# Key chunk 1 times the first state ahead of Z's projection on TensorE, and its right side directly behind chunk 0's on VectorE

## Chip, cores and metric

One Trainium2 chip, one of its cores. The metric is the device time of one execution in microseconds, lower is better. The kernel before takes 2731.98 us, the median of three runs.

## What is computed

Eight sequences of 512 tokens and 256 features go through a gated delta-rule attention layer with 16 heads of 128 and then through a three-layer MLP, each with a layer norm ahead of it, one behind it and a residual. The attention's recurrence is, per head and token,

```
M = M * exp(g_t)
Mk = k_t @ M
M = M + outer(k_t, (v_t - Mk) * b_t)
o_t = q_t @ M
```

and around it:

```
qkv = silu(conv4(layernorm(x) @ Wqkv));  z = layernorm(x) @ Wz
q, k = l2norm(q) / sqrt(128), l2norm(k);  beta = sigmoid(xn @ Wb);  g = -exp(A_log) * softplus(xn @ Wa + dt_bias)
out = (o * rsqrt(mean(o*o)) * norm_w * silu(z)) @ Wout
x = x + layernorm(out);  x = x + layernorm(mlp(layernorm(x)))
```

## The kernel before

The work is cut into 128 pairs of a head and a sequence (`PAIRS`), the head outermost. A pair's 512 tokens are four chunks of 128. Inside a chunk the recurrence is solved with the inverse of a 128x128 triangular matrix, which is built for all four chunks together in seven levels (`z_level`, `tx_level`, `mask_level`); from chunk to chunk a state `m` of 128x128 is carried on.

Everything is written by hand: each engine has one loop `for a in range(PAIRS + LAST_STAGE)`, whose body issues the steps of up to five pairs at once, since a pair passes through stages. In turn `a` the projections of Q, K and V belong to pair `a`, Z's projection, V's transposes and the first levels of the inverse to pair `a - 1`, the last levels to `a - 2`, the chunk-to-chunk recurrence to `a - 3`, and the output side (transpose of `o`, gating, output projection) to `a - 4`. The order of the calls in the body is the order of each engine's queue; semaphores join the engines. No planner moves anything.

The steps that this text speaks of, per turn, with the line by which the profile names their instruction:

- TensorE: `turn_v` (L1338, V's four transposes into `tr`), `project(Z)` (L1331, six matmuls of 512 columns into `pj`), `from_state_k(1)` (L1447, key chunk 1 times the state `m[0]`, into slot 0 of the bank `st`; an fp32 product, two passes in the trace), `z_level(4)` (L1399), `turn_o` (L1338, four transposes of `o` into `tr`), `solve(1)` (L1440, inverse times right side, into slot 1 of `st`), `outputs(0)` (L1461), `tx_level(4)` (L1410 and L1413), `z_first` (L1389), `out_project(0)` (L1486).
- VectorE: `mask_level(3)` (L1073), `inverse_norm` (L1023), `decay_b` (L1046, L1047), `state_scale` (L1035, makes `f`), `state(0)` (L1090, copies `m[0]` out of `st`), `rhs(0)` (L1103, right side of chunk 0 of the next pair, out of SBUF alone), `q_norm` (L1029), `decay_qk` (L1055, L1056), `rhs(1)` (L1108, right side of chunk 1, reads slot 0 of `st`), `mask_level(4)` (L1073), `gated` (L1126, makes `yt` from `tr` and the gate).
- GpSimd: `scale_b` (L461), which waits for `f`.

`from_state_k(c)` waits for the state that `state(c - 1)` leaves, `rhs(c)` for `from_state_k(c)`, `solve(c)` for `rhs(c)`. `mask_level(4)` waits for `z_level(4)`, `gated` for `turn_o`, `out_project(0)` for `gated`:

```
def from_state_k(c, p):
        wait_state(pe, m_ready, c - 1, p + 1)
        if c == 1:
            wait(pe, ks_ready, p + 1)
...
def gated(p):
        wait(dve, turned_o, p + 1)
...
def out_project(i, p):
        wait(pe, yt_ready, p + 1)
```

Of the kernel before, what the change touches and what calls it, by code (L numbers as in the profile page):

```python
# [71 lines left out]
def delta_heads(nc, ctx, sem, allocate, w_heads, w_gates, a_log, dt_bias, conv_w, norm_w, w_out, identity, masks,  # L72
# [140 lines left out]
    def wait(eng, s, count):  # L213

        if count > 0:
            eng.wait_ge(s, min(count, PAIRS))

    def wait_chunk(eng, s, c, count):

        if count > 0:  # L220
            eng.wait_ge(s, CH * (min(count, PAIRS) - 1) + c + 1)

    def wait_state(eng, s, c, count):

        if count > 0:
            eng.wait_ge(s, (CH - 1) * (min(count, PAIRS) - 1) + c + 1)
# [6 lines left out]
    def real(p):  # L233
        return 0 <= p < PAIRS

    def of(bufs, p):
        return bufs[p % len(bufs)]

    def chunk(c):
        return slice(P * c, P * c + P)  # L240
# [96 lines left out]
    with nc.Block() as block:  # L337
# [581 lines left out]
        def _(dve):  # L919
# [105 lines left out]
            def q_norm(p):  # L1025
                if real(p):
                    wait(dve, k2_ready, p + 1)
                    wait(dve, oms_ready, p - 3)
                    nc.vector.scalar_tensor_tensor(out=of(q2, p)[:, :], in0=of(k2, p)[:, 1, :], scalar=EPS * P,  # L1029
                                                   in1=of(k2, p)[:, 1, :], op0=ALU.mult, op1=ALU.min).then_inc(q2_ready, 1)  # L1030
# [65 lines left out]
            def rhs(c, p):  # L1096
                if real(p):
                    wait_chunk(dve, w_done, c, p)
                    if c == 0:
                        dve.wait_ge(filled, 6)  # L1100
                        wait(dve, v_tok_ready, p + 1)
                        wait(dve, kn_ready, p + 1)
                        nc.vector.scalar_tensor_tensor(out=r[:, 0, :], in0=of(v_tok, p)[:, 0, :],  # L1103
                                                       scalar=of(kn, p)[:, 0:1], in1=zeros[:, :],
                                                       op0=ALU.mult, op1=ALU.subtract).then_inc(r_ready[0], 1)
                    else:
                        wait_state(dve, km_done, c - 1, p + 1)
                        nc.vector.scalar_tensor_tensor(out=r[:, c, :], in0=of(v_tok, p)[:, c, :],  # L1108
                                                       scalar=of(kn, p)[:, c:c + 1], in1=st[:, 0, :],
                                                       op0=ALU.mult, op1=ALU.subtract).then_inc(r_ready[c], 1)  # L1110
# [93 lines left out]
            for a in range(PAIRS + LAST_STAGE):  # L1204
                convolve(V, 3, a - 1)
                mask_level(3, a - 2)
                inverse_norm(a - 1)
                decay_b(a - 1)
                state_scale(a - 1)
                state(0, a - 3)  # L1210
                rhs(0, a - 2)
                q_norm(a - 1)
                decay_qk(a - 1)
                rhs(1, a - 3)
                mask_level(4, a - 2)
                gated(a - 4)
                out_sums(a - 4)
                mask_first(a - 1)
                mask_level(5, a - 2)
                if a:  # L1220
                    decays(a)
                mask_level(1, a - 1)
                state(1, a - 3)
                mask_level(6, a - 2)
                rhs(2, a - 3)
                convolve(Q, 1, a)
                fill(0, a)
                convolve(Q, 2, a)
                mask_level(2, a - 1)
                convolve(Q, 3, a)  # L1230
                fill(1, a)
                convolve(K, 1, a)
                convolve(K, 2, a)
                state(2, a - 3)
                convolve(K, 3, a)
                fill(2, a)
                residual(a - 2)
                fill(3, a)
                rhs(3, a - 3)
                fill_low(a)  # L1240
                convolve(V, 1, a)
                fill(4, a)
                convolve(V, 2, a)
                fill(5, a)
                norms(a)
                if a == 0:
                    take_beta()
                    decays(a)
# [16 lines left out]
        def _(pe):  # L1265
# [42 lines left out]
            def project(i, p):  # L1308
                if real(p):
                    if i == Q:  # L1310
                        if p < 2:
                            pe.wait_ge(lo_done, KT * NSEQ)
                        else:
                            pe.wait_ge(of(xt_in, p), DMA * (p // 2))
                    if p % NSEQ == 0:
                        pe.wait_ge(w_split, 4 * (p // NSEQ) + i + 1)
                    if i in (Q, K):
                        wait(pe, part_taken[i], p - 3)
                        if i == Q:
                            wait_tap(pe, V, TAPS - 1, p)  # L1320
                        else:
                            wait(pe, gate_ready, p)
                    else:
                        wait_tap(pe, i - V, TAPS - 1, p + 1)
                    n = 0
                    cols = slice(P * i, P * i + P)
                    x_hi, x_lo = of(xt, p)[:, 0, :, :], of(xt, p)[:, 1, :, :]
                    hi, lo = of(w_hi, p // NSEQ), of(w_lo, p // NSEQ)
                    for kt in range(KT):
                        for w, x_ in ((hi, x_hi), (hi, x_lo), (lo, x_hi)):  # L1330
                            last = nc.tensor.matmul(pj[:, i % 2, :], w[:, kt, cols], x_[:, kt, :],  # L1331
                                                    start=(n == 0), stop=(n == 3 * KT - 1))
                            n += 1
                    last.then_inc(proj[i], 1)
# [20 lines left out]
            def turn_v(p):  # L1355
                if real(p):
                    wait(pe, silu[V], p + 1)
                    wait(pe, sums_k, p + 1)
                    wait(pe, k_tok_ready, p + 1)
                    turn(lambda c: vt[:, chunk(c)], turned_v)  # L1360
# [81 lines left out]
            def from_state_k(c, p):  # L1442
                if real(p):
# [3 lines that stand above are left out]
                    nc.tensor.matmul(st[:, 0, :], of(kq, p)[:, 0, chunk(c)], m[c - 1][:, :], start=True,  # L1447
                                     stop=True).then_inc(km_done, 1)
# [133 lines left out]
            for a in range(PAIRS + LAST_STAGE):  # L1582
                outputs(3, a - 4, signal=o_done)
                state_update(0, a - 3)
                tx_level(3, a - 2)
                turn_v(a - 1)
                project(Z, a - 1)
                fill(0, a)
                from_state_k(1, a - 3)
                z_level(4, a - 2)  # L1590
                turn_o(a - 4)
                solve(1, a - 3)
                out_bank_free(a - 3)
                outputs(0, a - 3)
                tx_level(4, a - 2)
                z_first(a - 1)
                out_project(0, a - 4)
                state_update(1, a - 3)
                z_level(1, a - 1)
                z_level(5, a - 2)  # L1600
                out_project(1, a - 4)
                tx_level(5, a - 2)
                project(Q, a)
                fill(1, a)
                z_level(6, a - 2)
                tx_level(1, a - 1)
                from_state_k(2, a - 3)
                project(K, a)
                fill(2, a)
                solve(2, a - 3)  # L1610
                z_level(2, a - 1)
                tx_level(6, a - 2)
                outputs(1, a - 3)
                tx_level(2, a - 1)
                outputs(2, a - 3)
                residual(a - 2)
                state_update(2, a - 3)
                turn_q(a)
                project(V, a)
                fill(3, a)  # L1620
                from_state_k(3, a - 3)
                correction(a - 2)
                turn_k(a)
                solve(3, a - 3)
                grams(a)
                fill(4, a)
                solve(0, a - 2)
                z_level(3, a - 1)
                if a == 0:
                    turn_beta()  # L1630
# [61 lines left out]
```

## Time and profile before

| what | us |
|---|---|
| median of 3 runs (lowest, highest) | 2731.98 (2730.87, 2734.3) |
| the profiled execution's own time | 2731.75 |
| its span | 2730.0 |
| TensorE busy | 2636.8 (97%) |
| VectorE busy | 2244.3 (82%) |
| ScalarE busy | 2248.2 (82%) |
| GpSimd busy | 2019.0 (74%) |

The span runs from the first to the last instruction, and the own time lies 1.75 us over it. Busy shares are means over all stages. TensorE's matmul ends are modelled by the profiler, so that a busy TensorE may hide short waits; where one matters it is read from the chain of waits and from the starts of weight loads. PE stands for TensorE, PEld for its weight loads, DVE for VectorE, ACT for ScalarE and POOL for GpSimd.

### The profile page before, as it was taken

The numbers are of one execution on the slowest core, as the hardware profiler recorded it, in microseconds if no ns is written. First come the engines' busy times: TensorE is split into PE (matmuls) and PEld (weight loads), VectorE is DVE, ScalarE is ACT, GpSimd is POOL, SyncE is SP. The second block draws the span as 40 slices with busy tenths as digits, with TensorE's granted clock in tenths as the row PEclk, the third lists the DMA queues.
The fourth block names the chain that finished last, engine by engine and source line by source line (L and its number), as shares of the span: only waits on it lengthen the run. The fifth ranks groups of instructions, "written<-read, shape, count | busy, mean of one in ns | idle before, by whom it ended". The sixth has DMA issues, their size and how long they took to land.

```text
span 2730.0 us, 71108 instructions
## 1 busy us (share of the span) xinstructions
PE 2636.8 (97%) x23972; PEld 2308.8 (85%) x23972; DVE 2244.3 (82%) x4904; ACT 2248.2 (82%) x7476; POOL 2019.0 (74%) x1823
## 2 busy tenths in 40 slices
PE   5899999999999999999999999999999999987998
PEld 4688888888888888888888888888888888876786
DVE  6788888888888888888888888888888888875353
ACT  4688888888888888888888888888888888876675
POOL 3477787787787777787777877877877777765564
PEclk8999999999999999999999999999999999998999
DMA  6222222222222222222221222222222223210010
GB/s 221 84 94 102 73 102 94 81 94 97 77 104 82 84 102 78 97 96 80 93 104 71 104 94 73 102 90 85 96 84 88 104 72 126 95 51 32 21 42 32
DMA packets 77957, 238.82 MB, mean 87 GB/s; under 512 B 8480, under 2 KB 23712, under 8 KB 61472
## 3 DMA queue, kind: packets, MB, share of 16 engines
q1 hardware_dynamic: 77600, 234.26, 24.3%
q8 instruction: 199, 3.26, 0.5%
q14 instruction: 158, 1.29, 0.2%
HBM read 221.12 MB, written 13.11 MB: 86 GB/s over the span
## 4 chain that ended last, share of the span: by engine, by line
PE 90%; DVE 4%; issue 2%; ACT 2%; POOL 1%; DMA 0%; DVEq 0%; SPq 0%; ACTq 0%; POOLq 0%
PE pj L1331 26%; PE pj L1486 9%; PE tr L1338 9%; PE g L1378 8%; PE st L1440 5%; PE op L1460 4%; PE op L1461 4%; PE st L1470 4%; PE st L1447 3%; PE g L1513 2%; PE bk L1399 2%; PE bk L1410 2%; PE bk L1413 2%; PE pj L1513 1%; PE bk L1430 1%
## 5 line engine op out<-in xcount | busy, mean ns | idle before, releaser
L996 DVE SCALAR_TENSOR_TENSOR conv<-pj,cw,conv 128x511 f32<-128x511 f32 (+2 forms) x1152 | 847.5, 745 | 51.2 <-ACT conv L687 37.3
L1331 PE MATMUL pj<-xt,w_hi 128*128 128x512 f32 x2048 | 686.3, 417 | 7.0 <-issue 7.0
L494 POOL TENSOR_TENSOR kq<-kq,cum 128x512 f32<-128x512 f32 x256 | 441.5, 1744 | 0.0
L1331 PE MATMUL pj<-xt,w_lo 128*128 128x512 f32 x1024 | 404.9, 395 | 0.0
L523 POOL TENSOR_TENSOR inv<-inv,x 128x512 f32<-128x512 f32 x128 | 148.1, 1157 | 344.9 <-ACT inv L746 344.9
L1331 PEld LDWEIGHTS pj<-xt,w_hi 128*128 128x128 f32 x2048 | 349.5, 191 | 53.2 <-issue 7.1
L687 ACT ACTIVATE conv<-pj,cw 128x512 f32<-128x512 f32 x384 | 266.1, 693 | 124.7 <-PE pj L1331 114.8
L1073 DVE TENSOR_TENSOR y<-bk,mask 128x256 f16<-128x256 f32 x512 | 216.5, 423 | 176.3 <-PE bk L1399 170.0
L530 POOL TENSOR_TENSOR attn<-attn,part 128x512 f32<-128x512 f32 x256 | 326.8, 1277 | 3.1 <-ACT part L769 3.1
L706 ACT ACTIVATE squares_out<-tr 128x128 bf16<-128x128 f32 x1024 | 273.6, 299 | 46.2 <-PE tr L1338 46.2
L1486 PE MATMUL pj<-wo,yt 128*128 128x256 f32 x1024 | 285.7, 402 | 0.8 <-DVE yt L1126 0.8
L738 ACT ACTIVATE x<-bk 128x256 f16<-128x256 f32 x512 | 196.6, 384 | 109.0 <-PE bk L1413 98.0
L461 POOL TENSOR_TENSOR b<-b,f 128x512 f32<-128x512 f32 x128 | 149.3, 1167 | 161.3 <-DVE f L1035 161.3
L1378 PE MATMUL g<-kq 128*128 128x256 f32 x1024 | 242.3, 379 | 0.0
L706 ACT ACTIVATION_READ_ACCUMULATOR squares_out<-tr 128x1 f32 x1024 | 234.8, 231 | 0.0
L681 ACT ACTIVATE u<-st,f 128x128 f32<-128x128 f32 x512 | 195.7, 382 | 45.3 <-PE st L1440 23.0
L1331 PEld LDWEIGHTS pj<-xt,w_lo 128*128 128x128 f32 x1024 | 193.6, 189 | 45.4
L769 ACT ACTIVATE part<-pj,oc 128x256 f32<-128x256 f32 x512 | 215.4, 477 | 9.9 <-issue 2.1
L1440 PE MATMUL st<-r,inv 128*128 128x128 f32 x1024 | 215.6, 292 | 2.8 <-DVE r L1108 2.5
L1440 PEld LDWEIGHTS st<-r,inv 128*128 128x128 f32 x1024 | 164.1, 189 | 56.6 <-DVE r L1108 24.7
L1461 PE MATMUL op<-u,qk 128*128 128x128 f32 x1024 | 198.6, 276 | 6.2 <-issue 6.2
L1378 PEld LDWEIGHTS g<-kq 128*128 128x128 f32 x1024 | 185.0, 191 | 19.8
(265 smaller groups left out, 7889.7 us busy)
## 6 DMA issues: line engine op xcount, KB each, us to landing
xt<-xt_scratch SPq DMA_DIRECT2D x126, 1024.0 KB, 4.8
decay<-decay_scratch SPq DMA_DIRECT2D x128, 256.0 KB, 5.3
cum<-cumdecay_scratch SPq DMA_DIRECT2D x128, 256.0 KB, 5.5
w_raw<-in_w_heads SPq DMA_DIRECT2D x16, 512.0 KB, 7.1
xt_scratch<-xt SPq DMA_DIRECT2D x8, 512.0 KB, 4.6
x_in<-in_x SPq DMA_DIRECT2D x8, 512.0 KB, 4.0
out<-kq SPq DMA_DIRECT2D x16, 256.0 KB, 2.3
kq<-in_x SPq DMA_DIRECT2D x6, 512.0 KB, 5.6
```

The lines of the kernel that those rows point to most:

```text
L494: last = nc.gpsimd.tensor_tensor(part, part, of(cum, p)[:, :], ALU.mult)
L530: nc.gpsimd.tensor_tensor(rows, rows, part[:, 2 * i:2 * i + 2, :], ALU.add).then_inc(added[i], 1)
L687: nc.scalar.activation(conv[:, i, :], pj[:, i % 2, :], ACT.Copy, scale=cw[:, i, p // NSEQ, TAPS - 1:TAPS]).then_inc(pre[i], 1)
L706: last = nc.scalar.activation(squares_out[:, row, c, :], tr[:, c, :], ACT.Square, accum_out=of(sums, p)[:, row, c:c + 1])
L996: nc.vector.scalar_tensor_tensor(out=conv[:, i, j:SEQ], in0=pj[:, i % 2, 0:SEQ - j], scalar=cw[:, i, p // NSEQ, TAPS - 1 - j:TAPS - j], in ...
L1073: nc.vector.tensor_tensor(y[level][:, :, :].rearrange("p c (g two w) -> p c g two w", two=2, w=w)[:, :, :, 0, :], ps[:, 0:CH * HALF].rearr ...
L1331: last = nc.tensor.matmul(pj[:, i % 2, :], w[:, kt, cols], x_[:, kt, :], start=(n == 0), stop=(n == 3 * KT - 1))
L1338: last = nc.tensor.transpose(tr[:, c, :], src(c), ident[:, :])
L1378: last = nc.tensor.matmul((g0, g1)[c // 2][:, cols], of(kq, p)[:, 0, chunk(c)], of(kq, p)[:, :, chunk(c)], start=True, stop=True)
L1440: nc.tensor.matmul(st[:, 1, :], of(inv, p)[:, c, :], r[:, c, :], start=True, stop=True).then_inc(w_done, 1)
L1461: mm = nc.tensor.matmul(op[:, c, :], of(qk, p)[:, c, :], u[:, c, :], start=(c == 0), stop=True)
L1486: last = nc.tensor.matmul(pj[:, i, DM * (c % 2):DM * (c % 2) + DM], yt[:, chunk(c)], of(wo, p // NSEQ)[:, :], start=True, stop=True)
```

## The change

Two calls move within the loop bodies. On VectorE `rhs(1, a - 3)` goes from behind `decay_qk` to directly behind `rhs(0, a - 2)`. On TensorE `from_state_k(1, a - 3)` goes from behind `project(Z, a - 1)` to ahead of it. No instruction is added or taken away, and each keeps its waits.

```diff
@@ -1209,9 +1209,9 @@
                 state_scale(a - 1)
                 state(0, a - 3)
                 rhs(0, a - 2)
+                rhs(1, a - 3)
                 q_norm(a - 1)
                 decay_qk(a - 1)
-                rhs(1, a - 3)
                 mask_level(4, a - 2)
                 gated(a - 4)
                 out_sums(a - 4)
@@ -1584,9 +1584,9 @@
                 state_update(0, a - 3)
                 tx_level(3, a - 2)
                 turn_v(a - 1)
+                from_state_k(1, a - 3)
                 project(Z, a - 1)
                 fill(0, a)
-                from_state_k(1, a - 3)
                 z_level(4, a - 2)
                 turn_o(a - 4)
                 solve(1, a - 3)
```

TensorE's order from `turn_v` to `turn_o` in one turn in the middle of the program, before:

```order
L1338 MATMUL tr<-ident,vt 128x128 x4
L1331 MATMUL pj<-xt,w_hi 128x512 x2
L1331 MATMUL pj<-xt,w_lo 128x512
L1331 MATMUL pj<-xt,w_hi 128x512 x2
L1331 MATMUL pj<-xt,w_lo 128x512
L1447 MATMUL st<-m,kq 128x128
L1399 MATMUL bk<-t,b_hi 128x64 x4
L1338 MATMUL tr<-ident,o 128x128 x4
L1440 MATMUL st<-r,inv 128x128
```

and of the change:

```order
L1338 MATMUL tr<-ident,vt 128x128 x4
L1447 MATMUL st<-m,kq 128x128
L1331 MATMUL pj<-xt,w_hi 128x512 x2
L1331 MATMUL pj<-xt,w_lo 128x512
L1331 MATMUL pj<-xt,w_hi 128x512 x2
L1331 MATMUL pj<-xt,w_lo 128x512
L1399 MATMUL bk<-t,b_hi 128x64 x4
L1338 MATMUL tr<-ident,o 128x128 x4
L1440 MATMUL st<-r,inv 128x128
```

The product of the first state has moved ahead of Z's six matmuls, directly behind V's transposes; `z_level(4)`, `turn_o` and `solve(1)` keep their order.

VectorE's order from `decay_b` to `gated` in the same turn, before:

```order
L1047 TENSOR_TENSOR b32<-g1,e0 128x256
L1035 SCALAR_TENSOR_TENSOR f0<-f0,beta 128x4
L1090 COPY m0<-st 128x128
L1103 SCALAR_TENSOR_TENSOR r<-v_tok3,kn3,zeros 128x128
L1029 SCALAR_TENSOR_TENSOR q20<-k20 128x4
L1055 TENSOR_TENSOR qk0<-g0,e0 128x256
L1056 TENSOR_TENSOR qk0<-g1,e0 128x256
L1108 SCALAR_TENSOR_TENSOR r<-v_tok2,kn2,st 128x128
L1073 TENSOR_TENSOR y4<-bk,mask 128x16x16
L1126 SCALAR_TENSOR_TENSOR yt<-tr,nw,gate1 128x512
```

and of the change:

```order
L1047 TENSOR_TENSOR b32<-g1,e0 128x256
L1035 SCALAR_TENSOR_TENSOR f0<-f0,beta 128x4
L1090 COPY m0<-st 128x128
L1103 SCALAR_TENSOR_TENSOR r<-v_tok3,kn3,zeros 128x128
L1108 SCALAR_TENSOR_TENSOR r<-v_tok2,kn2,st 128x128
L1029 SCALAR_TENSOR_TENSOR q20<-k20 128x4
L1055 TENSOR_TENSOR qk0<-g0,e0 128x256
L1056 TENSOR_TENSOR qk0<-g1,e0 128x256
L1073 TENSOR_TENSOR y4<-bk,mask 128x16x16
L1126 SCALAR_TENSOR_TENSOR yt<-tr,nw,gate1 128x512
```

`rhs(1)` (L1108) has moved three instructions forward; `gated` (L1126) still stands right behind `mask_level(4)`.

## Rows read from the trace of the kernel before

**Rows 1.** The page: busy time of each engine, and the chain by engine.

```profile
PE 2636.8 (97%) x23972; PEld 2308.8 (85%) x23972; DVE 2244.3 (82%) x4904; ACT 2248.2 (82%) x7476; POOL 2019.0 (74%) x1823
...
PE 90%; DVE 4%; issue 2%; ACT 2%; POOL 1%; DMA 0%; DVEq 0%; SPq 0%; ACTq 0%; POOLq 0%
```

**Rows 2.** The chain of waits, 1300 to 1345 us: start, us, what; each piece ends as printed.

```profile
1312.03 0.47 PE tr L1338 x4
1312.50 1.39 PE pj L1331 x6
1313.89 0.22 PE st L1447 x2
1314.11 0.12 PE bk L1399 x4
1314.23 0.47 PE tr L1338 x4
1314.70 0.41 PE st L1440 x2
1315.11 0.22 PE op L1461 x2
...
1315.57 0.22 PE g L1389 x4
1315.79 0.95 PE pj L1486 x4
...
1331.20 1.39 PE pj L1331 x6
```

**Rows 3.** Timeline of the weight loads, 1310.2 to 1317 us: start, us, what, idle before.

```profile
1314.62 0.30 PEld L1440 LDWEIGHTS st<-r,inv 128*128 128x128 f32 x2 [0.16 <-DVE r L1108]
1314.84 0.30 PEld L1461 LDWEIGHTS op<-u,qk 128*128 128x128 f32 x2
...
1315.62 0.73 PEld L1486 LDWEIGHTS pj<-wo,yt 128*128 128x128 f32 x4
```

**Rows 4.** Timelines of TensorE's `z_level(3)` and of VectorE; the last row is of the next turn.

```profile
1310.69 0.28 PE L1399 MATMUL bk<-t,b_hi 128*128 128x64 f16 x4
1311.01 0.42 DVE L1073 TENSOR_TENSOR y<-bk,mask 128x256 f16<-128x256 f32 x1
...
1312.15 0.29 DVE L1090 COPY m<-st 128x128 f32<-128x128 f32 x1
1312.35 1.22 DVE L1103 SCALAR_TENSOR_TENSOR r<-v_tok,kn,zeros 128x128 f32<-128x128 f32 x1
...
1314.22 0.35 DVE L1108 SCALAR_TENSOR_TENSOR r<-v_tok,kn,st 128x128 f32<-128x128 f32 x1
1314.48 0.42 DVE L1073 TENSOR_TENSOR y<-bk,mask 128x256 f16<-128x256 f32 x1
1314.82 0.74 DVE L1126 SCALAR_TENSOR_TENSOR yt<-tr,nw,gate 128x512 f32<-128x512 f32 x1
...
1331.31 1.00 DVE L1029 SCALAR_TENSOR_TENSOR q<-k 128x4 f32<-128x4 f32 x1
```

**Rows 5.** The waits, whole program: who waited for whom, us in total, times, longest.

```profile
PEld st L1440 <- DVE r L1108: 24.7, 132, 0.7
```

**Rows 6.** Timelines, TensorE's end and the start that waited for it.

```profile
1301.36 0.46 PE L1447 MATMUL st<-m,kq 128*128 128x128 f32 x2
1301.93 0.35 DVE L1108 SCALAR_TENSOR_TENSOR r<-v_tok,kn,st 128x128 f32<-128x128 f32 x1 [0.18 <-PE st L1447]
...
2528.90 0.60 PE L1338 MATMUL tr<-ident,o 128*128 128x128 f32 x4
2529.72 0.75 DVE L1126 SCALAR_TENSOR_TENSOR yt<-tr,nw,gate 128x512 f32<-128x512 f32 x1 [0.20 <-PE tr L1338]
...
2548.10 0.66 PE L1338 MATMUL tr<-ident,o 128*128 128x128 f32 x4
2548.80 0.75 DVE L1126 SCALAR_TENSOR_TENSOR yt<-tr,nw,gate 128x512 f32<-128x512 f32 x1 [4.56 <-PE tr L1338]
```

## The prediction

> **What bounds the kernel now.** I read the page first. TensorE is busy 97% of the span and makes up 90% of the chain that ended last [rows 1]. So time is won or lost only where TensorE waits or would have to wait, and the modelled matmul ends can hide waits of tenths of a microsecond. Next I took one turn of the loop in the chain of waits. V's transposes end and Z's projection begins at 1312.50, and again at 1331.20 [rows 2]: a turn takes 18.70 us, and 128 pairs of it make most of the span. Inside the turn, the chain shows each step of TensorE at its unwaited price but for one: `solve(1)` takes 0.41 us, where `from_state_k(1)`, also a two-pass fp32 product of one 128x128 tile, takes 0.22 [rows 2]. That is a wait worth 0.19 us, and the weight loads name its cause: the load of L1440 begins at 1314.62 after 0.16 us idle, released by `rhs(1)` [rows 3]. The list of waits has it 132 times, 24.7 us in all [rows 5], again 0.19 each. So the first wait in question is there in practically every turn, and 24 us is what it costs on its own.
>
> Then the timeline of VectorE tells what releases TensorE. `rhs(1)` runs from 1314.22 to 1314.57 [rows 4], and the load follows 0.05 behind. Less visible is a second one: `gated` runs from 1314.82 to 1315.56 [rows 4], and the first weight load of `out_project(0)` starts at 1315.62 [rows 3], 0.06 behind. That is the same distance as behind `rhs(1)`, so `out_project(0)` too starts when VectorE lets it, although TensorE's chain shows no gap there (`z_first` ends at 1315.57 + 0.22 = 1315.79, where the projection's piece begins [rows 2]). **The turn has two VectorE deadlines in a row**, `rhs(1)` for `solve(1)` and `yt` for `out_project(0)`, and the second is met with hardly anything to spare.
>
> **The change, part by part.** It adds and removes no instruction, and no DMA moves. TensorE's work per turn stays the same; only waits can change.
>
> *`rhs(1)` earlier.* It no longer stands behind `decay_qk`. Ahead of it remain `state(0)`, done at 1312.15 + 0.29 = 1312.44, and `rhs(0)`, at the latest done at 1312.35 + 1.22 = 1313.57 [rows 4]. So its right side is ready by some 1313.9, and `solve(1)` cannot wait for it any more: 0.19 us per turn is given back at that place. `q_norm` and `decay_qk` come later by at most one `rhs(1)`, 0.27 us start to start (1314.22 to 1314.48), in turns like this one. In turns like the next, `q_norm` takes 1.00 us and ends at 1332.31 [rows 4], which is 1.46 after the start of that turn's `state(0)`, and `rhs(1)` fits into that time. Either way `decay_qk` ends by 1314.6, and `z_first`, which needs it, starts only near 1315.57. I cost that at nothing; the cover is a full microsecond of TensorE's work.
>
> *`from_state_k(1)` earlier.* It now waits for `m[0]` with Z's six matmuls queued behind it, and all of TensorE behind those. V's transposes end at 1312.50 [rows 2], and their successor's weight load would normally be under way before that. `m[0]` is ready at 1312.44, so the load starts at 1312.44 + 0.05 = 1312.49. A pair of passes that starts from such a wait takes from the load at 1314.62 [rows 3] to the end at 1314.70 + 0.41 = 1315.11 [rows 2], which is 0.49. So `from_state_k(1)` ends at 1312.98. Z's projection adds 1.39: 1314.37. `z_level(4)` adds 0.12: 1314.49. `turn_o` adds 0.47: 1314.96, where it ends at 1314.70 today [rows 2]. **Up to this point the turn has lost 0.26 us.** `m[0]` cannot come earlier to meet this: VectorE's chain to it starts at `mask_level(3)`, 1311.01, right behind the end of TensorE's own `z_level(3)` at 1310.69 + 0.28 = 1310.97 [rows 4], and five instructions follow one another from there without a gap. It moves with TensorE, turn for turn.
>
> *TensorE's own path from there.* With `solve(1)` at 0.22, then 0.22 for `outputs(0)`, and the time from there to `out_project(0)` as before (1315.79 less 1315.33, 0.46), TensorE would be ready for `out_project(0)` at 1314.96 + 0.90 = 1315.86, 0.07 later than today.
>
> *What is late next.* `gated` reads what `turn_o` leaves in `tr`. Today `turn_o` ends 0.12 us before `gated` starts, so that is no wait. Now it ends at 1314.96, and `gated` can start only behind it. Two such waits are in the trace, both in the last turns: 0.04 behind the end (2548.76 to 2548.80) and 0.22 (2529.50 to 2529.72) [rows 6]. I take 0.04, since the other followed at 0.20 another instruction of VectorE: 1315.00. Today's start is 1314.82, so **`yt` comes 0.18 later**, and with its 0.74 and the distance of 0.06 the load of `out_project(0)` is at 1315.80 where it was at 1315.62. This is more than the 0.07 of TensorE's own path, so it decides. `mask_level(4)`, which stands ahead of `gated`, can start at about 1314.5 and ends before 1315.0; it decides nothing.
>
> After `out_project(0)` every step of TensorE, VectorE and ScalarE of the turn is later by the same 0.18, and I found no wait behind it that has its other end ahead of the change. So the turn grows by **0.18 us**, and the wait at `solve(1)` has been traded for one at `from_state_k(1)` and a longer one at `out_project(0)`.
>
> **The sum.** In the last four turns the MLP's work stands between, so I count 124: 124 x 0.18 = +22 us. Against the profiled execution's own 2731.75 that is 2754; its distance to the median of 2731.98 is 0.2 us, and 2754 stands for both.
>
> *Bounds.* The unknown is what a waited product costs in the new place. Low: it adds only the 0.19 that `solve(1)` pays; then `turn_o` ends at 1314.89, `yt` is 0.11 later, +14 us, 2746. High: `gated` starts as far behind `turn_o` as `rhs` behind its product, 1301.82 to 1301.93, 0.11 [rows 6]; then +0.25, +31 us, 2763. I stand nearer to the middle, since 0.49 and 0.04 come from the same instructions in the same situation.
>
> **The rivals.**
>
> *It gets faster.* If `m[0]` were no wait for TensorE, `turn_o` would still end at 1314.70 and `gated` could start at 1314.74 instead of 1314.82; `out_project(0)` would gain 0.08 and not the 0.19 of `solve(1)`, because `yt` is next. That is -10 us, 2722. The point from which it decides is a loss ahead of `turn_o` under 0.08, for which `m[0]` would have to be ready 0.18 earlier. For it speaks that transposes leave TensorE some slack in its weight loads; against it, that `m[0]` is ready 0.06 before V's transposes end while a next load belongs well ahead of that. Chance 0.04.
>
> *The two waits cancel*, within 0.2% of before, 5.5 us, which is about what a measurement of this kernel can tell from no change: the loss ahead of `turn_o` would have to lie between 0.04 and 0.12. Chance 0.06.
>
> *`yt` is not what decides.* If `gated` is not held by `turn_o`, TensorE's own path gives +0.07 per turn, +9 us, 2741. It speaks for this that the chain of waits of before never names `gated`; against it, that the instruction reads the very bank. Chance 0.08.
>
> *Weight loads run ahead.* While `solve(1)` waits today, no load of `outputs(0)` runs: it begins at 1314.84, behind both loads of `solve(1)` [rows 3]. If instead Z's first loads got ahead of the waiting product, up to one pass, 0.11 (half of 0.22), would be saved: +0.07, +9 us, 2741. Chance 0.04. The Trainium skill, page "TensorE: Matmul & The Clock Gate", section "Architectural detail: the array is 16x 32x32, not 1x 128x128", says that TensorE's queue can pull weight loads ahead of matmuls in flight. By that rule the case would be this one; the trace's loads do run ahead of matmuls, but not past a load that waits.
>
> *`gated` starts late*, 0.22 behind `turn_o` as in the one row at 2529.72 [rows 6]: 1315.18, +0.36 per turn, +45 us, 2777. Chance 0.06.
>
> **How the numbers follow.** The forecast, the trade of one wait for a longer one, has 0.72, with a range of its own of 2746 to 2763. With the two cases at 2741 it is 0.84, and the range is 2740 to 2765. Faster 0.04; same 0.06; slower 0.72 + 0.08 + 0.04 + 0.06 = 0.90.
>
> **What would show it.** In the changed kernel's profile: the turn at 18.88 us; the wait for `m` (L1090) at the load of L1447, some 124 times, with the pair ending 0.48 behind V's transposes; no wait of L1440 for L1108 at `solve(1)`; and L1126 idle for `tr` of L1338 in each turn with a start 0.04 behind it. If the turn is shorter than 18.70, `m[0]` did not hold TensorE. If it is 18.77 with L1126 unheld, the second deadline was wrong. If L1126 waits but for something else, its releaser is what I missed.

## The result, and the profile after

The changed kernel takes 2761.16 us, the median of four runs (2759.37 to 2761.58), beside 2731.51 us for the kernel before (2730.87 to 2734.3, four runs). The ratio is 1.0106, with a 95% interval of 1.0091 to 1.0121: **slower by 29.6 us**, where +22 us were forecast. The ratio's interval is clear of 1, so the change is slower, by about one per cent.

The top of the page, as in [rows 1]:

```profile
span 2759.8 us, 71108 instructions
...
PE 2664.0 (97%) x23972; PEld 2289.6 (83%) x23972; DVE 2217.9 (80%) x4904; ACT 2246.9 (81%) x7476; POOL 2018.4 (73%) x1823
```

TensorE's busy time is longer by 27.2 us than in [rows 1] with the same instructions, although nothing was given to it to do. The durations of its matmul records, added up, are only 3.0 us longer (6555.7 us against 6552.7). The records overlap, busy time counts what overlaps once, and a short wait shows as less overlap and not as idle time. The weight loads are the other way round: their durations add up to 3419.1 us in both profiles, and their busy time is 19.2 us shorter. So neither number is the work, and the place has to be found in the list of waits. In that list of the changed kernel (us in total, times, longest) these lines answer to [rows 5]:

```profile
PEld st L1447 <- DVE m L1090: 29.1, 126, 0.7
...
PEld pj L1486 <- DVE yt L1126: 10.0, 46, 1.1
...
PEld st L1440 <- DVE r L1108: 2.4, 5, 0.7
```

The 132 waits of `solve(1)` for `rhs(1)` are down to 5. In their place stand 126 for `m[0]`, 0.23 us each, and a wait of `out_project(0)` for `yt`, listed 46 times. The chain of waits of the changed kernel in the turn that begins at 1347 us (start, us, what), beside [rows 2]:

```profile
1346.88 0.47 PE tr L1338 x4
1347.36 0.47 PE st L1447 x2
1347.82 1.39 PE pj L1331 x6
1349.21 0.13 PE bk L1399 x4
1349.35 0.47 PE tr L1338 x4
1349.82 0.22 PE st L1440 x2
1350.04 0.22 PE op L1461 x2
```

The waited product is here at 0.47 and `solve(1)` at 0.22, the forecast's terms to a hundredth (0.48 and 0.22). In the same turn, the weight load of `out_project(0)` and what VectorE and GpSimd do (timelines: start, us, engine, line, what, idle before):

```profile
1347.00 0.28 DVE L1090 COPY m<-st 128x128 f32<-128x128 f32 x1
1347.20 0.34 DVE L1103 SCALAR_TENSOR_TENSOR r<-v_tok,kn,zeros 128x128 f32<-128x128 f32 x1
1347.93 0.35 DVE L1108 SCALAR_TENSOR_TENSOR r<-v_tok,kn,st 128x128 f32<-128x128 f32 x1 [0.39 <-PE st L1447]
1348.20 0.26 DVE L1029 SCALAR_TENSOR_TENSOR q<-k 128x4 f32<-128x4 f32 x1
...
1349.39 0.42 DVE L1073 TENSOR_TENSOR y<-bk,mask 128x256 f16<-128x256 f32 x1
1349.86 0.75 DVE L1126 SCALAR_TENSOR_TENSOR yt<-tr,nw,gate 128x512 f32<-128x512 f32 x1
...
1347.23 1.21 POOL L461 TENSOR_TENSOR b<-b,f 128x512 f32<-128x512 f32 x1 [0.91 <-DVE f L1035]
1348.59 0.64 POOL L468 TENSOR_SCALAR_AFFINE_SELECT b<-b 128x512 f32<-128x512 f32 x1
...
1347.33 0.30 PEld L1447 LDWEIGHTS st<-m,kq 128*128 128x128 f32 x2 [0.22 <-DVE m L1090]
1347.55 0.30 PEld L1331 LDWEIGHTS pj<-xt,w_hi 128*128 128x128 f32 x2
...
1350.66 0.73 PEld L1486 LDWEIGHTS pj<-wo,yt 128*128 128x128 f32 x4
```

`turn_o` ends at 1349.82 and `gated` starts at 1349.86, the 0.04 that was assumed; its end, 1350.61, releases the load of `out_project(0)` at 1350.66. `mask_level(4)`, which stands ahead of `gated`, is not what holds it: where nothing else does, as in the turn below, `gated` starts 0.33 behind the start of `mask_level(4)`, and here 0.47. So far all is as forecast. The turn before, beginning at 1328 us, is another kind:

```profile
1327.99 0.28 DVE L1090 COPY m<-st 128x128 f32<-128x128 f32 x1
1328.19 1.21 DVE L1103 SCALAR_TENSOR_TENSOR r<-v_tok,kn,zeros 128x128 f32<-128x128 f32 x1
1329.32 0.33 DVE L1108 SCALAR_TENSOR_TENSOR r<-v_tok,kn,st 128x128 f32<-128x128 f32 x1
1329.58 0.48 DVE L1029 SCALAR_TENSOR_TENSOR q<-k 128x4 f32<-128x4 f32 x1
1329.98 0.41 DVE L1055 TENSOR_TENSOR qk<-g,e 128x256 f32<-128x256 f32 x1
1330.31 0.41 DVE L1056 TENSOR_TENSOR qk<-g,e 128x256 f32<-128x256 f32 x1
1330.64 0.41 DVE L1073 TENSOR_TENSOR y<-bk,mask 128x256 f16<-128x256 f32 x1
1330.97 0.74 DVE L1126 SCALAR_TENSOR_TENSOR yt<-tr,nw,gate 128x512 f32<-128x512 f32 x1
...
1328.21 1.04 POOL L461 TENSOR_TENSOR b<-b,f 128x512 f32<-128x512 f32 x1 [0.90 <-DVE f L1035]
1329.40 0.64 POOL L468 TENSOR_SCALAR_AFFINE_SELECT b<-b 128x512 f32<-128x512 f32 x1
...
1331.76 0.73 PEld L1486 LDWEIGHTS pj<-wo,yt 128*128 128x128 f32 x4 [0.20 <-DVE yt L1126]
```

Here `rhs(0)` begins 0.02 ahead of GpSimd's L461 and does not end before it (1329.40, against 1329.25). `rhs(1)` follows, and `q_norm`, which works on four columns, comes into GpSimd's next instruction, L468, and ends with it: 1330.06, against 1330.04. In all 46 such turns of this profile it ends 0.01 to 0.02 behind L468. Both `decay_qk`, `mask_level(4)` and `gated` then run nose to tail, so `gated` starts 2.98 behind `state(0)`, against 2.86 in the other turn, and `turn_o`, which ended at 1330.81, holds it no more.

Taken over turns 3 to 122 of each profile, with the turns parted by L1103 over or under 0.8 us, the medians are these (from the start of L1090, in us; worked out from the starts and durations in the traces):

```
kernel  L1103  turns  turn   q_norm        decay_qk ends  gated starts  load of out_project(0)
before  long     30   18.70  1.34 to 1.49  2.15           2.67          3.46
before  short    90   18.70  0.46 to 1.46  2.13           2.67          3.46
after   long     43   19.01  1.60 to 2.07  2.74           2.99          3.78
after   short    77   18.90  1.20 to 1.46  2.12           2.86          3.66
```

To the nanosecond, the median turns are 18.699 before and 18.895 (short) and 19.012 (long) after. With 46 long turns in the 128, 124 x 0.196 + 46 x 0.117 is 29.7 us, which is the result.

### The profile page after: what moved, and what is told of

Same layout as the page of the kernel before. It is cut to its first block, busy times and chain, and to the rows that moved or that the text cites. A ratio compares the mean times of both kernels' runs of the same rounds, so it can differ in the third digit from the quotient of the medians.

```text
span 2759.8 us, 71108 instructions
## 1 busy us (share of the span) xinstructions
PE 2664.0 (97%) x23972; PEld 2289.6 (83%) x23972; DVE 2217.9 (80%) x4904; ACT 2246.9 (81%) x7476; POOL 2018.4 (73%) x1823
## 4 chain that ended last, share of the span: by engine, by line
PE 90%; DVE 3%; issue 2%; ACT 2%; POOL 1%; DMA 0%; SPq 0%; DVEq 0%; ACTq 0%; POOLq 0%
PE pj L1331 26%; PE pj L1486 9%; PE tr L1338 9%; PE g L1378 8%; PE st L1447 5%; PE st L1440 4%; PE op L1460 4%; PE op L1461 4%; PE st L1470 4%; PE g L1513 2%; PE bk L1399 2%; PE bk L1410 2%; PE bk L1413 2%; PE pj L1513 1%; PE bk L1430 1%
## 5 line engine op out<-in xcount | busy, mean ns | idle before, releaser
L461 POOL TENSOR_TENSOR b<-b,f 128x512 f32<-128x512 f32 x128 | 147.1, 1149 | 161.6 <-DVE f L1035 161.6
L1108 DVE SCALAR_TENSOR_TENSOR r<-v_tok,kn,st 128x128 f32<-128x128 f32 x384 | 132.7, 346 | 98.5 <-PE st L1447 98.4
L1440 PE MATMUL st<-r,inv 128*128 128x128 f32 x1024 | 202.5, 279 | 1.3 <-DVE r L1108 1.2
```

Of the source, the lines that this page charges most:

```text
L1440: nc.tensor.matmul(st[:, 1, :], of(inv, p)[:, c, :], r[:, c, :], start=True, stop=True).then_inc(w_done, 1)
```

## The experiments

All times are medians on one chip per group; "before" is the kernel before on the same chip.

### Each half alone, and one instruction's place

**pe_only** makes TensorE's half of the change and leaves VectorE's order as before:

```diff
+                from_state_k(1, a - 3)
                 project(Z, a - 1)
                 fill(0, a)
-                from_state_k(1, a - 3)
```

> Only TensorE's half of the change: from_state_k(1) ahead of Z's projection, VectorE's order as before. My theory (gated is held by turn_o in every turn, and the further 0.12 us in about 4 turns of 10 come from q_norm, which behind rhs(1) runs into GpSimd's next instruction): q_norm stands where it stood, so every turn is 18.89 us, none 19.01, in all 2731.5 + 124 x 0.19, about 2755. Rival A (the 0.12 us belong to TensorE's move): both kinds of turn stay, 2761. Rival B (solve(1) still waits for rhs(1), as VectorE's queue is unchanged): over 18.95 in every turn, 2762 or more.

Measured: 2757.67 us against 2732.5, ratio 1.0087 (1.0073 to 1.0101). The median turn is 18.90 us with a long L1103 and 18.90 with a short one, `gated` starts at 2.86 in both. In the list of waits, `solve(1)`'s load waits for `rhs(1)` 6 times instead of 132:

```profile
PEld st L1440 <- DVE r L1108: 2.6, 6, 0.7
```

Rivals A and B both fall: nothing of the 0.12 is left, and `solve(1)` does not wait, since TensorE now comes to it after `rhs(1)`'s old end. TensorE's half alone costs 25 us, and in this form VectorE's half is not needed for anything.

**dve_only** makes VectorE's half alone:

```diff
                 rhs(0, a - 2)
+                rhs(1, a - 3)
                 q_norm(a - 1)
                 decay_qk(a - 1)
-                rhs(1, a - 3)
```

> Only VectorE's half: rhs(1) directly behind rhs(0), TensorE's order as before. My theory: rhs(1) holds VectorE's queue until from_state_k(1) ends behind Z's projection, so it is as late as before, and q_norm behind it comes to stand in the time of GpSimd's k_tok product (L502) and is held to its end; yt comes some 1.5 us later, the turn is about 20.2 us, in all about 2915. Rival A (q_norm is not held, only the queue is late): yt is 0.75 us later, about 2825. Rival B (order on VectorE does not matter, as rhs(1) starts when it did): 2731.

Measured: 2916.43 us against 2732.5, ratio 1.0671 (1.0657 to 1.0686). Two turns of its VectorE and GpSimd timelines show why:

```profile
1308.08 0.35 DVE L1108 SCALAR_TENSOR_TENSOR r<-v_tok,kn,st 128x128 f32<-128x128 f32 x1 [1.52 <-PE st L1447]
1308.35 0.94 DVE L1029 SCALAR_TENSOR_TENSOR q<-k 128x4 f32<-128x4 f32 x1
...
1328.30 0.35 DVE L1108 SCALAR_TENSOR_TENSOR r<-v_tok,kn,st 128x128 f32<-128x128 f32 x1 [1.53 <-PE st L1447]
...
1308.22 1.05 POOL L502 TENSOR_TENSOR k_tok<-k_tok,e 128x512 f32<-128x512 f32 x1
```

`rhs(1)` waits 1.52 us with the queue behind it, and `q_norm`, then issued into GpSimd's L502, ends at 1309.29, 0.02 behind L502's end at 1309.27. This is the third GpSimd instruction with which it ends, after L461 (before the change, and in the short turns after it) and L468 (in the long turns). The forecast of 2915 needed both parts, the late queue and the hold; for the queue alone 2825 had been put down.

**q_first** is the changed kernel with `q_norm` ahead of `rhs(1)`:

```diff
                 rhs(0, a - 2)
+                q_norm(a - 1)
                 rhs(1, a - 3)
-                q_norm(a - 1)
                 decay_qk(a - 1)
```

> The changed kernel with q_norm ahead of rhs(1) again (rhs(0), q_norm, rhs(1), decay_qk). My theory: q_norm never meets GpSimd's second instruction, all turns are 18.89 us, about 2755. Rival A (the long turns come from rhs(0) being held for 1.2 us as such): 2761, with turns of 19.01 us.

Measured: 2757.06 us against 2732.5, 1.0087 (1.0073 to 1.0101). Its profile has 30 turns with a long L1103, and the median turn of these is 18.90 as in the others. One instruction of four columns, put back ahead, takes the 19.01 us turns away. This settles the second part of the loss; the time, 2757, is 2 us over the 2755 expected, inside the spread of its runs (2755.24 to 2757.91).

### Taking the wait for the state away

**mid_z** issues `from_state_k(1)` between the second and the third matmul of Z's projection:

```diff
-            def project(i, p):
+            def project(i, p, between=None):
+                if between and not real(p):
+                    between()
...
                             n += 1
+                            if between and n == 2:
+                                between()
...
-                from_state_k(1, a - 3)
-                project(Z, a - 1)
+                project(Z, a - 1, between=lambda: from_state_k(1, a - 3))
```

> The changed kernel with from_state_k(1) between the second and the third matmul of Z's projection, so that m[0] is ready before TensorE comes to it. My theory (out_project(0) is held by yt, and yt by turn_o, or by decay_qk where q_norm was held): no wait for m; turns with a short rhs(0) 18.62 us, those with a long one 19.01; about 77 x -0.08 + 43 x 0.31, +7 us, about 2739. Rival A (the only thing lost is the wait at from_state_k(1), and solve(1)'s 0.19 us are gained): -24 us, 2708. Rival B (the accumulation broken up by another product costs time by itself): over 2745.

Measured: 2735.51 us against 2732.5, 1.0014 (1.0005 to 1.0022). Short turns are at 18.64, long ones at 19.01; 25 turns of its profile are long where I had reckoned with 43, hence 2735 and not 2739 (its eleven executions lie between 2733.38 and 2739.63). Rival A, 2708, is out: with no wait for `m` at all and `solve(1)` unwaited, a short turn gains 0.06 us, not 0.19. Rival B is out as well; the broken-up projection takes 0.46 and 0.92 us in the chain, 1.38 in sum, against 1.39 in one piece (lines past 1307 are up to four higher in this kernel, as the edit adds lines):

```profile
1315.31 0.46 PE pj L1333 x2
1315.76 0.22 PE st L1451 x2
1315.98 0.92 PE pj L1333 x4
```

**mid_z_q_late** is mid_z with `q_norm` behind `gated`:

```diff
                 rhs(1, a - 3)
-                q_norm(a - 1)
                 decay_qk(a - 1)
                 mask_level(4, a - 2)
                 gated(a - 4)
+                q_norm(a - 1)
                 out_sums(a - 4)
```

> mid_z with q_norm moved behind gated on VectorE. My theory: in no turn is anything between rhs(0) and gated held by GpSimd's second instruction, so the turns of 19.01 us go and all are 18.64: 2732 - 124 x 0.06, about 2725. Rival (q_norm is held in its new place too and makes mask_first late): long turns remain, 2732 or more.

Measured: 2724.59 us against 2729.87, 0.998 (0.9971 to 0.9989). All turns 18.64, whether L1103 is long (19 of 120) or short; `q_norm` takes 0.15 us in its new place.

### The deadline of the output projection

The last move fills the wait of `out_project(0)` with work that stood behind it:

```diff
-                out_project(0, a - 4)
                 state_update(1, a - 3)
+                out_project(0, a - 4)
```

It was made in the changed kernel (**after_su**), in the kernel before (**before_su**) and in mid_z_q_late (**mid_z_q_late_su**).

> The changed kernel with state_update(1) ahead of out_project(0) on TensorE, 0.22 us of work that stood behind it. My theory (what the changed kernel pays is the wait of out_project(0) for yt; TensorE's own path is only some 0.05 us longer than before): the wait is filled, turns are 18.74 us with a short rhs(0) and about 18.8 with a long one, in all about 2738. Rival A (the loss is the wait for m[0], which nothing gives back): stays at 2761. Rival B (u(1) is late, so that state_update(1) waits in its place): 2750 or more.

> The kernel before with the same move of state_update(1). My theory: out_project(0) was held by yt for 0.04 us only and solve(1) still waits for rhs(1), so a turn loses 0.04 at most: about 2727. Rival (the deadline of yt cost as much before as after the change): 2710 or less.

> mid_z_q_late with state_update(1) ahead of out_project(0). My theory: both of VectorE's deadlines are then met, solve(1)'s 0.19 us and the hidden 0.04 are gained in full, turns are 18.48 us, in all 2732 - 124 x 0.22, about 2705. Rival A (state_update(1) now waits for ScalarE's u(1)): some 0.1 us per turn less gained, about 2717. Rival B (turn_o still sets yt and yt the turn): 2725, as mid_z_q_late.

Measured, with before at 2729.87 us for all three: after_su 2739.5 (1.0032, 1.0019 to 1.0044), before_su 2725.47 (0.9987, 0.9978 to 0.9995), mid_z_q_late_su 2705.88 (0.991, 0.9895 to 0.9925). In after_su the list of waits still has `m[0]`, and `out_project(0)`'s wait for `yt`, listed 46 times in the changed kernel, once:

```profile
PEld st L1447 <- DVE m L1090: 29.4, 127, 0.6
...
PEld pj L1486 <- DVE yt L1126: 1.1, 1, 1.1
```

The wait for `m[0]` is as long as in the changed kernel, and yet 20 of its 29.6 us are back. Rival B is out too: the moved `state_update(1)` (L1470) waits for ScalarE's `u` 3 times in the whole program, as in the changed kernel. So what the changed kernel loses is not the wait at `from_state_k(1)`, which would be paid for by `solve(1)` but for 0.07, but the `yt` that this wait delays. With the wait filled in both, the short turns are 18.75 in after_su and 18.67 in before_su, so that TensorE's own path is 0.08 longer by the change (0.07 was forecast). In before_su the same move is worth 4.4 us, 0.04 per turn, by which `yt` was binding before.

mid_z_q_late_su beats both kernels, by 24 us and by 55 (2761.16 less 2705.88, from different groups). Its chain of waits in one turn:

```profile
1318.10 0.47 PE tr L1342 x4
1318.57 0.46 PE pj L1333 x2
1319.04 0.22 PE st L1451 x2
1319.26 0.92 PE pj L1333 x4
1320.18 0.13 PE bk L1403 x4
1320.31 0.47 PE tr L1342 x4
1320.78 0.22 PE st L1444 x2
1321.00 0.22 PE op L1465 x2
...
1321.68 0.28 PE st L1474 x2
1321.96 0.87 PE pj L1490 x4
```

Each piece stands at its unwaited price, and the median turn is 18.48 us: both of VectorE's deadlines are met.

### The share of long turns

The profiles of before and after had 33 and 46 turns with a long L1103.

> The changed kernel once more, for the share of turns in which rhs(0) is held by GpSimd (46 of 128 in its profile, 33 in that of the kernel before). If the share is a matter of chance in each execution, it will be another number, between some 20 and 50, and the execution's time will be 2755 plus 0.12 us for each such turn. If the change itself raises it, it will be near 46 again.

Measured: 26 in its profile, in an execution of 2760.47 us; the median of its two is 2759.09 against 2729.99 (1.0106, 1.0076 to 1.0135). The rule that I had put down gives 2758.1 for 26 turns, 2.4 us under the execution. The share changes from one execution of the same kernel to the next; over all ten other profiles it lies between 22 and 46 of 128. The single executions scatter by about 2 us besides, so this run's time cannot confirm the 0.12 us per turn. Its turns can: turns 3 to 122 take 2274.57 us in the first profile, with 43 long ones, and 2272.43 us in this one, with 23, which is 0.11 us for each long turn.

## Why the prediction was right or wrong

*The wait at `solve(1)`, 0.19 us per turn, is given back.* Right: 132 waits became 5.

*The wait for `m[0]`, 0.26 us lost ahead of `turn_o`'s end.* Right. The pair takes 0.47 in place of 0.22, and pe_only, which makes TensorE's half alone, shows the same wait. `m[0]` moved with TensorE, as argued: V's transposes end 0.35 us behind L1090's start before and 0.36 after.

*`gated` is next, 0.18 us per turn.* Right in mechanism and, for the short turns, within 0.02 in size: by the medians `gated` starts 0.19 later, 0.04 behind `turn_o`, and the turns are 0.196 longer. after_su and before_su show that this is where the time is lost, and mid_z that it also bounds what the move could ever have gained, 0.06 where 0.08 was put down.

*"`q_norm` and `decay_qk` come later by at most one `rhs(1)` ... Either way `decay_qk` ends by 1314.6 ... I cost that at nothing."* **This step failed**, in the turns in which `rhs(0)` is held. I looked at the length of the instructions in the queue and not at what GpSimd would be doing at the new time of `q_norm`. In those turns it meets L468, `decay_qk` ends 0.59 us later than before (2.74 against 2.15), and the cover that I named, `z_first`, was not the one that mattered: `mask_level(4)` and `gated` stand behind it in the same queue. For the same reason "`mask_level(4)` decides nothing" was wrong there. It cost 0.117 us in 46 turns, 5.4 us. With the 0.016 per turn by which the short turns are longer than 0.18, 2.0 us, that is nearly all of the 7.6 us between forecast and result.

*The range.* 2761 lies near the upper end of the range of 2746 to 2763, but not for the reason that was given for that end, a `gated` 0.11 behind `turn_o`; it was 0.04 behind. That the cost of the missed step fitted in was luck, and its size hangs on how many long turns an execution has.

*The rivals.* Weight loads did not run past the waiting one: in the turn at 1347, Z's first load starts at 1347.55, behind the loads of the waiting product (1347.33), and the chain has Z's projection at its full 1.39. `gated` did not start 0.22 late; the single row of before stays unexplained. That `yt` does not decide is refuted by after_su.

## What to carry to other kernels

A wait that is taken off the busiest engine is worth only the distance to the next deadline behind it: line up all the instructions of that engine which start a constant 0.05 us behind another engine's end, and take the second of them before pricing the first. An instruction of a few columns is not free to move if it can be held by another engine; look at what that engine does at the new time, in each kind of turn. And where a consumer must come before its input, put it inside a long group of its own engine, and fill the next wait with work that is ready, instead of moving it to the front.

## What the hardware showed that I had not expected

In these traces, VectorE instructions that take both inputs from SBUF do not pass a running GpSimd instruction: `q_norm`, 0.15 us free, took 0.48 beside L468, 0.94 beside L502 and 1.00 beside L461 [rows 4], and ended each time about 0.02 us behind it. `rhs(0)` was held too, 1.21 instead of 0.34, and ended 0.15 behind L461. `rhs(1)`, which reads one of its inputs from PSUM, took its 0.35 in the middle of L461 at 1347.93, and the same in each of the 79 turns of that profile in which it lay inside L461. The Trainium skill, page "GPSIMD Engine Reference", section "1. Specifications", puts it as contention with VectorE instructions that have two SBUF inputs or use a two-port mode. By that rule `rhs(0)` and `q_norm` can be held and `rhs(1)` cannot, and the trace agrees.

What decides whether `rhs(0)` is held stays open. Where it is not, L461 takes 1.22 us instead of 1.04, so that one of the two always pays. In both kinds of turn L461 starts some 0.02 us behind `rhs(0)` (medians 0.023 in the long and 0.025 in the short turns of the changed kernel, with ranges that overlap), so the recorded starts do not tell it. The number of long turns changed between two executions of the same kernel from 46 to 26 of 128.
